# Graph attention kernel: the last superblock of each layer as two units of 31 visits

## The edit

Superblock 25, the last of each layer, is worked off as two units of 31 visits. Each unit has its own wait for its gathers, its own chain and its own visits. The carry of the maxima goes from the first unit to the second, so there are NU = 27 units to a layer instead of 26. The second unit reads its masks and its edge terms from buffer 0, loaded by extra transfers, while its gathered rows stay in the second half of ring buffer 1. In layer 0 the edge terms of the whole superblock are masked in the first unit's chain, stored, and loaded again for the second unit. The last visit, which is empty, is not gathered, so the last superblock has 61 gathers. The functions of PE, ACT and DVE are split in `chain` and `visits`.

```diff
+NU = NSB + 1
+VT = NV - HG
...
+                    def load_tail(with_t):
+                        sp.dma_start(strow[0:HG, 0, :], struct[VT:NV, :]).then_inc(struct_loaded[0], 16)
+                        for f in range(2):
+                            sp.dma_start(flags[:, 0, f, 0:HG], perv[f:f + 1, VT:NV]).then_inc(struct_loaded[0], 16)
+                        if with_t:
+                            load_tail_ti()
+
+                    def load_tail_ti():
+                        sp.dma_start(tirow[0:HG, 0, :], tirows[VT:NV, :]).then_inc(ti_loaded[0], 16)
...
-                        for h in range(2):
-
-                            sp.wait_ge(s["struct_used"], l * NSB + NSB - 2 + h + 1)
+                        sp.wait_ge(s["struct_used"], l * NU + NSB - 1)
+                        load_tail(True)
+                        for q in range(2):
+                            next_rd(l, NSB - 1, 0, q)
+                        for h in (1, 0):
+                            sp.wait_ge(s["struct_used"], l * NU + NU - h)
                             load_rows(h, h, True)
-                            if h == 0:
-                                for q in range(2):
-                                    next_rd(l, NSB - 1, 0, q)
 
                     sp.wait_ge(s["slots_free"], 4 + 2 * (L * NSB - 1))
                     sp.dma_start(xagain, x.rearrange("(t p) d -> p t d", p=P)).then_inc(s["x_again"], 16)
...
-                    def superblock(l, pr, h, fresh_wait):
+                    def superblock(l, pr, h, fresh_wait, last=False):
                         m_sb = 2 * pr + h
                         g = l * NSB + m_sb
                         pool.wait_ge(s["index_staged"], g + 1)
-                        for k in range(G):
+                        for k in range(G - (NV - NVIS) if last else G):
                             if k % HG == 0:
 
                                 pool.wait_ge(s["slots_free"], 2 * g + 1 + k // HG)
                                 pool.sem_inc(s["pool_paused"], 1)
                             p.indirect_dma_start(ring[:, h * G + k, 0:ROW], None, table,
                                                  bass.IndirectOffsetOnAxis(ixs[:, h, k:k + 1], 0))\
-                                .then_inc(gathered[h], 16)
+                                .then_inc(tail_gathered if last and k >= HG else gathered[h], 16)
...
+                    def chain(l, pr, h, fresh, part=None):
+
+                        whole, tail = part is None, part == 1
+                        n = G if whole else HG
+                        b = 1 - h if tail else h
+                        q0 = HG if tail else 0
+                        unit = 2 * pr + h + (1 if tail else 0)
+                        gu, gs = l * NU + unit, l * NSB + 2 * pr + h
...
+                        if tail:
+                            dve.wait_ge(tail_gathered, 16 * (NVIS - VT) * (l + 1))
+                        elif h:
+                            dve.wait_ge(gathered[h], 16 * (l * (G * NP2 - HG) + G * (pr + 1) - (0 if whole else HG)))
+                        else:
+                            dve.wait_ge(gathered[h], 16 * G * pair)
...
-                        if fresh:
+                        if fresh and not tail:
                             dve.wait_ge(t_gathered[h], 16 * pair)
                             dve.wait_ge(ti_stored[h], 16 * pr + 1)
...
+                        elif fresh:
+                            dve.wait_ge(ti_loaded[b], 16)
+                            t_row = tirow[0:n, b, 0:P]
...
+                    def last_pair(l, fresh):
+                        superblock(l, NP2 - 1, 0, fresh)
+                        for q in range(2):
+                            chain(l, NP2 - 1, 1, fresh, q)
+                            visits(l, NP2 - 1, 1, q, False)
```

More of the change, by code:

```diff
@@ L187, in build @@
             brow = sb("brow", [1, 2, G + 1])
+            tbrow = sb("tbrow", [1, 2, HG + 1])
             drop = sb("drop", [1, 2])
@@ L537, in _ @@
                             superblock(0, pr, h, [items + (EXTRA + 2) // 2, items + (EXTRA + 1) // 2])
-                    with pool.Fori(EPAIRS + 1, NP2) as pr:
+                    assert EPAIRS + 2 == NP2
+                    for pr in range(EPAIRS + 1, NP2):
                         for h in range(2):
-                            superblock(0, pr, h, T_STORES)
+                            superblock(0, pr, h, T_STORES, h == 1)
                     with pool.Fori(1, L) as l:
                         layer_start(l)
-                        with pool.Fori(0, NP2) as pr:
+                        with pool.Fori(0, NP2 - 1) as pr:
                             for h in range(2):
                                 superblock(l, pr, h, None)
+                        for h in range(2):
+                            superblock(l, NP2 - 1, h, None, h == 1)
                     pool.wait_ge(s["x_again"], 16)
@@ L633, in pick, with chain @@
                         last.then_inc(s["d_picked"], 1)
-                    def superblock(l, pr, h, edges, picks=True):
+                    def chain(gu, h, n, edges=None):
+                        back = brow if n == G else tbrow
+                        pe.wait_ge(s["logits_cols"], gu + 1)
+                        if edges is not None:
+                            pe.wait_ge(s["ea_kept"], edges)
+                        pause()
+                        t.transpose(banks[6][0:n, 0:P], scol[:, 0:n], ident[:, :]).then_inc(s["logits_rows"], 1)
+                        pe.wait_ge(s["prefix_max"], gu + 1)
+                        pause()
+                        t.transpose(banks[7][0:1, 0:n], fmax[0:n, P - 1:P], ident[0:n, 0:n]).then_inc(s["tails_row"], 1)
+                        pe.wait_ge(s["carry_row"], gu + 1)
+                        pause()
+                        t.transpose(banks[6][0:n, 0:1], crow[:, h, 0:n], ident[0:1, 0:1]).then_inc(s["carry_cols"], 1)
+                        pe.wait_ge(s["suffix_max"], gu + 1)
+                        pause()
+                        t.transpose(banks[7][0:1, 0:n], bmax[0:n, 0:1], ident[0:n, 0:n]).then_inc(s["heads_row"], 1)
+                        pe.wait_ge(s["back_row"], gu + 1)
+                        pause()
+                        t.transpose(banks[6][0:n, 0:1], back[:, h, 1:n + 1], ident[0:1, 0:1]).then_inc(s["back_cols"], 1)
+                        pe.wait_ge(s["w_rows"], gu + 1)
+                        pe.wait_ge(s["maxima_made"], gu + 1)
+                        pause()
+                        t.transpose(banks[7][:, 0:n], wrow[0:n, :], ident[0:n, 0:n])
+                        t.transpose(banks[7][:, n:2 * n], lastmax[0:n, :], ident[0:n, 0:n])
+                        for k in range(L):
+                            last = t.transpose(banks[7][:, (2 + k) * n:(3 + k) * n], tirow[0:n, h, k * P:(k + 1) * P],
+                                               ident[0:n, 0:n])
+                        last.then_inc(s["w_cols"], 1)
+                        pe.wait_ge(s["w_cols"], gu + 1)
+                        pe.sem_inc(s["struct_used"], 1)
+                        pe.wait_ge(s["carry_factor"], gu + 1)
+                        t.matmul(banks[6][:, 0:1], ones_row[:, :], drop[:, 1:2], start=True, stop=True)\
+                            .then_inc(s["factor_spread"], 1)
+                        if edges is not None:
+                            pe.wait_ge(s["fcol_made"], gu + 1)
+                        pause()
@@ L636, in superblock, with visits @@
+                    def visits(l, pr, h, q, edges, picks):
                         g = l * NSB + 2 * pr + h
                         nxt = (2 * pr + h + 1) * 2 * NWORD
[L639 to L668, removed]
-                        t.matmul(banks[6][:, 0:1], ones_row[:, :], drop[:, 1:2], start=True, stop=True)\
-                            .then_inc(s["factor_spread"], 1)
@@ L672, in superblock @@
-                        if edges:
-                            pe.wait_ge(s["fcol_made"], g + 1)
-                        pause()
-                        with pe.Fori(0, 2) as q:
[L676 to L702, removed]
@@ new lines, in visits @@
+                        for bi, (b0, n) in enumerate(BATCH):
+                            B = l * DLAYER + (2 * pr + h + 1) * DSB + q * NBT + bi
+                            for u in range(b0, b0 + n):
+                                gv = (g * 2 + q) * HG + u
+                                pe.wait_ge(s["hot_made"], gv + 1)
+                                pe.wait_ge(s["weighted"], gv + 1)
+                                if u % 2 == 0:
+                                    pe.wait_ge(s["acc_done"], gv + 1 if u == 0 else gv)
+                                t.matmul(visit_sum(u), hot[:, u % 8, :],
+                                         ring[:, bass.ds(h * G + q * HG + u, 1), :], start=True, stop=True)\
+                                    .then_inc(s["summed"], 1)
+                            if bi == 0 and picks:
```

(153 more changed lines are left out.)

189 lines of the change are left out of this document (66 added, 123 removed).

## The program it belongs to

```python
def layer(h_in, p):
    h = h_in @ Wl
    a = (h @ asl)[src_f] + (h @ adl)[dst_f] + ea_f @ (Wel @ ael)
    a = jnp.where(a > 0, a, 0.2 * a)
    m = jax.ops.segment_max(a, dst_f, num_segments=n)
    ea = jnp.exp(a - m[dst_f])
    denom = jax.ops.segment_sum(ea, dst_f, num_segments=n)
    alpha = ea / denom[dst_f]
    out = jax.ops.segment_sum(h[src_f] * alpha[:, None], dst_f, num_segments=n) + bl
    mu = jnp.mean(out, axis=-1, keepdims=True)
    var = jnp.var(out, axis=-1, keepdims=True)
    out = (out - mu) * jax.lax.rsqrt(var + 1e-05) * gl + bel
    return (out, None)
...
x = _layernorm(x + h)
```

## Baseline

| | us |
|---|---|
| median of 3 runs | 6558.3 |
| lowest and highest | 6545.03, 6559.81 |
| the profiled execution | 6540.85 |
| its span | 6539.1 |
| POOL busy (share of the span) | 4656.3 (71%) |
| PE busy | 4191.0 (64%) |
| DVE busy | 3574.3 (55%) |
| ACT busy | 1925.6 (29%) |

### Profiler output for the unedited kernel

How to read it: one execution, slowest core, us unless ns; L and a number is a source line. 1 busy time by engine, 2 the same in 40 slices (tenths; PEclk the granted TensorE clock), 3 DMA queues, 4 the chain that set the end, 5 groups by cost and what they waited for, 6 DMA issues and landing times.

```text
span 6539.1 us, 140421 instructions
## 1 busy us (share of the span) xinstructions
PE 4191.0 (64%) x20821; PEld 3574.1 (55%) x20822; DVE 3574.3 (55%) x13782; ACT 1925.6 (29%) x6111; POOL 4656.3 (71%) x4900
## 2 busy tenths in 40 slices
PE   7788878788887445655555655654565555555565
PEld 6677777777775334444444444443444444444444
DVE  4555555555556545555555555564555555555557
ACT  2344343443442222222222222222222222222223
POOL 6677777777777277777777777727777777777772
PEclk6666666766655555555555555555555555555555
DMA  6444444444442122222222222212222222222221
GB/s 203 130 135 136 131 141 134 133 135 133 136 126 88 56 74 80 80 86 80 80 81 80 80 86 80 80 51 74 85 80 80 86 80 80 81 80 80 86 80 56
DMA packets 288091, 630.74 MB, mean 96 GB/s; under 512 B 119997, under 2 KB 161105, under 8 KB 287777
## 3 DMA queue, kind: packets, MB, share of 16 engines
q0 software_dynamic: 160368, 321.48, 18.9%
q1 hardware_dynamic: 122653, 300.81, 13.4%
q10 hardware_dynamic: 4756, 5.61, 0.3%
HBM read 604.82 MB, written 22.68 MB: 96 GB/s over the span
## 4 chain that ended last, share of the span: by engine, by line
POOL 50%; PE 22%; issue 20%; DVE 5%; ACT 1%; DMA 1%; DVEq 1%; ACTq 0%; POOLq 0%; SPq 0%
POOL ring L484 50%; PE bank L686 9%; PE bank L567 6%; PE bank L576 4%; PE bank L631 1%; DVE nodes L981 0%; ACT ring L902 0%; DVE hot L1198 0%; DVE stats L989 0%; DVE hbuf L1034 0%; DVE ring L1167 0%; DVE nodes L1193 0%; DVE tirow L1123 0%; DVEq L1193 0%; PE bank L601 0%
## 5 line engine op out<-in xcount | busy, mean ns | idle before, releaser
L484 POOL DMA_INDIRECT ring<-table,ixs x4836 | 4593.0, 950 | 1723.5 <-issue 1703.3
L686 PE MATMUL bank<-ring,hot 128*128 x9672 | 2630.3, 440 | 502.4 <-DVE hot L1198 214.5
L686 PEld LDWEIGHTS bank<-ring,hot 128*128 128x128 f32 x9672 | 2150.3, 312 | 736.7 <-issue 728.9
L1193 DVE TENSOR_TENSOR nodes<-nodes,bank 128x134 f32 x4836 | 1422.8, 294 | 1336.6 <-PE bank L686 966.3
L902 ACT ACTIVATE ring<-ring,wcol x4836 | 1452.1, 388 | 145.6 <-DVE ring L1167 140.4
L1198 DVE TENSOR_SCALAR hot<-iota_row,rdcol 128x128 f32<-128x128 f32 x4836 | 1393.5, 308 | 72.3 <-issue 36.6
L891 ACT ACTIVATE wrow<-diff 62x128 f32<-62x128 f32 x78 | 24.1, 309 | 3383.1 <-DVE diff L1155 3383.1
L631 PE MATMUL bank<-dsplit,hot_t 128*128 x4836 | 690.1, 183 | 336.4 <-issue 99.7
L631 PEld LDWEIGHTS bank<-dsplit,hot_t 128*128 128x128 bf16 x4836 | 532.4, 117 | 615.1 <-issue 539.0
L644 PE MATMUL bank<-ident,scol 128*62 128x128 f32 x78 | 30.6, 393 | 999.3 <-DVE scol L1117 999.3
L567 PEld LDWEIGHTS bank<-vcol,eat 128*128 128x128 f32 (+1 forms) x3136 | 577.8, 275 | 1.4 <-issue 0.9
(11 more groups left out here) (198 smaller groups left out, 1515.8 us busy)
## 6 DMA issues: line engine op xcount, KB each, us to landing
rdall<-rdrows SPq DMA_DIRECT2D x158, 992.0 KB
ea<-in_edge_attr SPq DMA_DIRECT2D x197, 512.0 KB
ring<-table,ixs POOLq DMA_INDIRECT x4836
table<-hbuf SPq DMA_DIRECT2D x36, 256.0 KB, 2.3
strow<-struct SPq DMA_DIRECT2D x80, 77.5 KB
tirow<-tirows SPq DMA_DIRECT2D x54, 93.0 KB
tnat<-tcol SPq DMA_DIRECT2D x195, 12.0 KB
out<-nodes SPq DMA_DIRECT2D x12, 256.0 KB
```

The costliest lines, as they stand in the source:

```text
L484: p.indirect_dma_start(ring[:, h * G + k, 0:ROW], None, table, bass.IndirectOffsetOnAxis(ixs[:, h, k:k + 1], 0))\
L686: t.matmul(visit_sum(u), hot[:, u % 8, :], ring[:, bass.ds(h * G + q * HG + u, 1), :], start=True, stop=True)\
L1193: v.tensor_tensor(own, own, visit_sum(u), ALU.add)\
```

## A guess before measuring

Gathers run without a pause, so each layer ends a fixed stretch after its last gather and only that stretch changes. +7.5 - 7 - 7 + 2 = -4.5 us gave 6554 us, 8 in 10 between 6541 and 6566.

## Measured

New time over old: 0.9969, so close to no change.

The changed kernel takes 6530.44 us (median of 6 runs, 6525.11 to 6535.53) against 6554.13 us before (median of 6 runs beside them). The ratio is 0.9969 with a 95% interval of 0.9959 to 0.9979: 0.31% faster, about 20 us by the ratio; the two medians lie 23.7 us apart. Its profiled execution has a span of 6523.3 us, where that of before has 6539.1.

What follows compares the result with a forecast made beforehand.

Steps and rivals of the forecast that it cites:

- In layers 1 and 2 the wait of 16 us goes, a second chain of 9 us comes.: Last superblock of layers 1 and 2: DVE's 16 us wait for the last gathers goes, a second 9 us chain comes.
- The visits take 22.8 us for 31, as before.: Last superblock: each half's 31 visits keep the 22.8 us read from the kernel before.
- Layer 1 wins about 7 us.: End of layer 1: chain, visits, chain, visits without a wait take about 64 us instead of about 71.
- Layer 0 loses 7 to 8 us, because the edge terms are gathered behind all visits.: End of layer 0: first chain still waits for edge terms, 1.25 us sooner; second chain costs about 9 us.
- a gain above 0.3% needs layer 0 to win: Whole kernel: above 0.3% faster only if layer 0 wins too, which POOL's order forbids; chance 7%.
- In layer 2 the collision with POOL's additions costs 2 us more.: End of layer 2: POOL's seven additions move later and meet the second unit's visits; 0 to 5 us more, likeliest 2.
- The sum.: Whole kernel: layer 0 +7.5, layers 1 and 2 -7 each, collision +2, together -4.5 us, under 0.1%.
- The time and its range: Whole kernel: 6554 us, 8 in 10 between 6541 and 6566; within 0.3% of before 88%.
- The bad case of 6568 us: Layer ends: new tail-row loads or moved additions hold DVE another 10 us or so; slower by over 0.3% 5%.

## Review

### Why the prediction was wrong

The main cause of the measured gain is that the first half of the last superblock of layers 1 and 2 no longer waits for the second half's gathers. With that wait put back and all else of the change kept, the kernel took 6562.94 us, 0.23% more than the kernel before, where the change as it is takes 0.31% less. The last superblocks of layers 1 and 2 took 14.6 and 16.1 us longer, and in layer 1 DVE stood for 15.23 us before the logits. That part was forecast. In the traces the gain came out larger than forecast mainly because the change also takes the visits out of their loop and writes them out, about 8.4 us in three layers.

- **In layers 1 and 2 the wait of 16 us goes, a second chain of 9 us comes.** Right. In layer 1 the wait of 15.98 us is gone, and the two chains took 8.75 and 9.09 us.
- **The visits take 22.8 us for 31, as before.** This is the step that failed. The forecast carried over the time of visits in a loop of two passes, but the change also writes them out, one copy for each unit, since each needs its own chain in front. In layer 1 they took 21.28 and 21.14 us, so 42.42 for both halves instead of 45.25. A kernel that was left as it was, except that these visits were written out on DVE, PE and ACT, took 0.14% less (interval 0.05% to 0.24%), about 9 us, with the visits of layer 1 at 42.27 us. The term was missing three times in the forecast: 2.8 us in layer 0, 2.8 in layer 1 and about 2.7 in layer 2.
- **Layer 1 wins about 7 us.** It won 10.1: 16.1 from the opening to the end of the wait, less 8.8 for having two chains instead of one, and 2.8 of cheaper visits. The narrower chains gave some tenths, as their copy of the weights takes 0.42 us instead of 0.69.
- **Layer 0 loses 7 to 8 us, because the edge terms are gathered behind all visits.** The mechanism was right and the size was off: it lost 3.1 us. The visits were 2.8 us cheaper (42.47 instead of 45.29), the edge terms came 2.3 us sooner after the superblock's opening and not 1.25 (16.01 instead of 18.28), and the chains of 8.07 and 8.75 us stand against one of 8.62. DVE waited 15.37 us for the edge terms there. With their gather moved ahead of the second 31 visits the last superblock of layer 0 took 59.98 us instead of 75.30, and the kernel 6515.36 us, 0.48% below the kernel before. So the forecast was right that the order on POOL holds back layer 0. That a gain above 0.3% needs layer 0 to win did not hold for the measured ratio: it came to 0.31% with layer 0 losing, though its interval (0.21% to 0.41%) leaves both sides open.
- **In layer 2 the collision with POOL's additions costs 2 us more.** It cost 6.8 us instead of 5.6, so 1.2 more, within the forecast's 0 to 5. The forecast had it in the visits; 5.6 us of it sit in the closing arithmetic behind them, because DVE was ahead of the additions by then.
- **The sum.** Forecast +7.5 - 7 - 7 + 2 = -4.5 us. The profiled executions give +3.1 - 10.1 - 14.9 + 5.6 and +0.5 for the rest, -15.8. Of the 11.3 us between the two, about 8.4 are the written-out visits; the rest is in the earlier edge terms of layer 0, the chains and the smaller collision. The timed gain, about 20 us by the ratio (interval 14 to 27) and 23.7 by the medians, is larger than the traces account for; the 4 to 8 us between were not found.
- **The time and its range, 6554 us and 6541 to 6566.** Measured were 6530.44 us. The missing visits alone would have brought the forecast to about 6545 us, still inside its range, so they are not the whole of this miss. It also rested on a median of 6558.3 us for the kernel before, where six runs gave 6554.13, and the 8 us by which the medians lie further apart than the traces are unexplained. The bad case of 6568 us was added up wrongly: 10 us above the forecast of 6554 is 6564.

The collision in layer 2 showed in single operations: while POOL added, a `TENSOR_SCALAR` of DVE (VectorE) took 1.49 us instead of 0.20 and operations with two inputs in SBUF 1.26 to 1.88 us instead of 0.24, while the reciprocal kept its 0.46 and the additions into `nodes`, whose second input is in PSUM, their 0.29. The Trainium skill, "SBUF — State Buffer", section "SBUF: two separate sides", says that VectorE and GpSimd (POOL) share a port pair as a lock, which one instruction holds to its end: on VectorE's side one in a 2-port mode or, against a GpSimd operation that reads SBUF, one with two SBUF inputs. The trace agrees.

### What to carry to other kernels

When a stage ends on gathered or loaded data, compare the consumer's idle time before the last piece with the fixed cost of one more piece: here 16 us of wait against 9 us of chain, and only the difference is won. Look for every input of the early piece, as one gather at the end of the queue (the edge terms) takes the whole start away. When a change also turns a loop into written-out code, that has an effect of its own, so time it alone: here it was worth about 9 us on the kernel before, where the whole change is worth about 20.

### What the runs showed of the hardware

In layer 1, 62 visits in a loop of two passes cost 45.25 us (22.8 and 22.4 for the two halves), written out 42.27, and in the changed kernel 42.42. In the loop, DVE shows idle times before its additions ended by "issue" (nothing that the profile shows was waited for) of 0.84 and 0.61 us, and 0.36 us on entering the second pass:

```profile
4295.08 0.29 DVE L1193 TENSOR_TENSOR nodes<-nodes,bank 128x134 f32 x1 [0.84 <-issue]
...
4317.45 0.29 DVE L1193 TENSOR_TENSOR nodes<-nodes,bank 128x134 f32 x1 [0.61 <-issue]
```

Written out on all three engines, the longest such time in that layer is 0.30; with DVE alone written out, one of 0.50 stayed. The cost is shared between the engines: in 62 visits 1.4 us went with PE's visits alone written out, 1.2 with DVE's (in layer 0 1.9 and 1.0). The Trainium skill, "Advanced Engine Details and Errata", section "Control Flow Timing", gives 51 ns for a branch and 108 ns for compare-and-branch; at one compare-and-branch for each of the two passes that is an estimated 0.2 us on an engine. The trace agrees that the branches are a small part: 0.36 us of idle time at the second pass, against 3.0 in all. What in the looped form costs the rest was not tried.

A loop of one pass behaved as written-out code: with each half's visits in such a loop the products had a fixed shape in the trace, where those in the loop of two passes have none, and 31 visits took 21.47 us.

Layer 0 up to its last superblock took 1993.65, 1994.64, 2000.58, 2000.35, 2010.87 and 2004.24 us in the profiled executions of six kernels: the kernel before, the change, the kernel before with its last visits written out, and the change with one-pass loops, with the wait for all gathers, and with the edge terms gathered early. None of these edits changes the work of that stretch. A difference of 10 us between two single executions therefore says nothing by itself here; what is read is the stretches of the last superblock, which carry the edits.
